# Projection by query tiles in four bursts with the copies on ScalarE, and the bias applied to the input by GpSimd

## The edit

The projection of a sequence is cut into four query tiles, one after each of the places (step, tile of scores) in `PROJ`. Each takes its own turn in the ring, and ScalarE takes each out with a plain copy. VectorE adds no bias any more. Instead GpSimd forms bias times gate and adds the product to x, sequence by sequence, in the first part (the last two in attention steps), so that out = (x + bias * g) + a @ w_proj * g. GpSimd's two last operations for a sequence move from step 0 to step 2, and the store from step 1 to step 3. The last sequence is multiplied by the gate straight from PSUM.

```diff
+PROJ = ((0, 9), (1, 9), (2, 6), (2, 9))
...
-                if k_ == 9 and g_ == 0:
-                    ITEMS.append(("proj", g_, 0))
+                if (g_, k_) in PROJ:
+                    ITEMS.append(("proj", g_, k_))
...
-                if g == 0 and (not isinstance(b, int) or b >= 2):
+                if g == 2 and (not isinstance(b, int) or 2 <= b < B) or g == 0 and isinstance(b, int) and b == B:
                     finish(b - 2)
+                if isinstance(b, int) and (b, g) in ((0, 2), (1, 0)):
+                    bias_gate(B - 2 + b)
...
+            def bias_gate(b):
+                wait(pool, g_stored, b + 1)
+                wait(pool, x_biased, b)
+                nc.gpsimd.tensor_tensor(bg[:, :, :], gate_all[:, bass.ds(b * TB, TB), :],
+                                        bias[:, :].rearrange("p (o d) -> p o d", o=1).broadcast_to([P, TB, D]),
+                                        ALU.mult).then_inc(bg_ready, 1)
+                wait(pool, bg_ready, b + 1)
+                x = x_all[:, bass.ds(b * TB, TB), :]
+                nc.gpsimd.tensor_tensor(x, x, bg[:, :, :], ALU.add).then_inc(x_biased, 1)
...
             with pool.Fori(1, B - 2) as b:
                 low_parts(b)
+                bias_gate(b - 1)
...
+            def copy_projected(b, u, src):
+                wait(act, proj_done, b * TB + u + 1)
+                wait(act, f_ready, b)
+                nc.scalar.activation(sS[:, u, :], src[:, u * P:(u + 1) * P], ACT.Copy).then_inc(s_ready, 1)
...
+                    if (g, k) == (2, 6) and (not isinstance(b, int) or 2 <= b < B):
+                        copy_projected(b - 2, 2, at("proj", 2, 6))
...
+                if (g, 9) in PROJ and (not isinstance(b, int) or 2 <= b < B):
+                    copy_projected(b - 2, PROJ.index((g, 9)), at("proj", g, 9))
+                if g == 0 and isinstance(b, int) and b == B:
+                    for u in range(TB):
+                        copy_projected(b - 2, u, at("proj", 0, 9))
...
-            def projected(b, src, dst):
-                wait(dve, proj_done, b + 1)
-                nc.vector.tensor_tensor(dst, src.rearrange("p (t d) -> p t d", t=TB),
-                                        bias[:, :].rearrange("p (o d) -> p o d", o=1).broadcast_to([P, TB, D]),
-                                        ALU.add).then_inc(s_ready, 1)
...
-                    if t == 4 and g == 0 and (later or b >= 2):
-                        wait(dve, f_ready, b - 2)
-                        projected(b - 2, at("proj", 0), sS[:, :, :])
...
-            projected(B - 1, m_ps[1][:, 1, :], s_last)
-            dve.wait_ge(s_ready, B)
-            nc.vector.tensor_tensor(s_last, s_last, gate_all[:, NT - TB:NT, :], ALU.mult).then_inc(sg_last, 1)
+            dve.wait_ge(proj_done, TB * B)
+            nc.vector.tensor_tensor(s_last, m_ps[1][:, 1, :].rearrange("p (t d) -> p t d", t=TB),
+                                    gate_all[:, NT - TB:NT, :], ALU.mult).then_inc(sg_last, 1)
...
-            def project(b, src, dst):
-                for u in range(TB):
-                    for c in range(TB):
-                        last = nc.tensor.matmul(dst[32 * c:32 * c + 32, u * P:(u + 1) * P],
-                                                src[:, u * P + 32 * c:u * P + 32 * c + 32], wp[:, :], start=True, stop=True)
+            def project(src, dst, u):
+                for c in range(TB):
+                    last = nc.tensor.matmul(dst[32 * c:32 * c + 32, u * P:(u + 1) * P],
+                                            src[:, u * P + 32 * c:u * P + 32 * c + 32], wp[:, :], start=True, stop=True)
                 last.then_inc(proj_done, 1)
...
                 values(b, g - 1, 2)
+                projection(b, g, 6)
...
                 values(b, g - 1, 1)
                 values(b, g - 1, 3)
-                if g == 0 and (not isinstance(b, int) or 2 <= b < B):
-                    projection(b)
+                projection(b, g, 9)
```

More of the change, by code:

```diff
@@ L87, in attn_ffn_block @@
         x_all = sb("x_all", [P, NT, D])
+        bg = sb("bg", [P, TB, D])
         gate_all = sb("gate_all", [P, NT, D])
@@ L153, in attn_ffn_block @@
             sem("shift_chain"), sem("msp_ready"), sem("mt_done"), sem("mt_copied"))
+        bg_ready, x_biased = sem("bg_ready"), sem("x_biased")
         sg_last, last_ready = sem("sg_last"), sem("last_ready")
@@ L215, in there @@
                 return not (isinstance(b, int) and b < 0) and exists(b, g + 1)
-            return not isinstance(b, int) or 2 <= b <= B
+            return not isinstance(b, int) or 2 <= b < B or b == B and g == 0
         def emptied(b, item):
@@ L224, in emptied @@
                 return mt_copied, b * NG + g + 2
-            return s_ready, b - 1
+            return s_ready, (b - 2) * TB + PROJ.index((g, k)) + 1
         def wait_free(eng, b, kind, g, k=0):
@@ L352, in step @@
                     write_last_parts(*LAST_WRITES[NG * b + g:NG * b + g + 2])
-                if g == 1 and (not isinstance(b, int) or 2 <= b < B):
+                if g == 3 and (not isinstance(b, int) or 2 <= b < B):
                     store(b - 2)
@@ L485, in step @@
                     divide(b - 1)
-                if g == 0 and (not isinstance(b, int) or b >= 2):
+                if g == 2 and (not isinstance(b, int) or 2 <= b < B) or g == 0 and isinstance(b, int) and b == B:
                     finish(b - 2)
+                if isinstance(b, int) and (b, g) in ((0, 2), (1, 0)):
+                    bias_gate(B - 2 + b)
             def divide(b):
                 wait(pool, spread, b * 16 + 16)
-                wait(pool, proj_done, b)
+                wait(pool, proj_done, b * TB)
                 nc.gpsimd.tensor_tensor(AT[:, :], FT[:, :], SU[:, :], ALU.mult).then_inc(divided, 1)
             def finish(b):
-                wait(pool, s_ready, b + 1)
+                wait(pool, s_ready, b * TB + TB)
                 pool.wait_ge(g_stored, B)
@@ L500, in finish @@
                 wait(pool, sg_ready, b + 1)
+                pool.wait_ge(x_biased, B)
                 nc.gpsimd.tensor_tensor(fo[:, :, :], sS[:, :, :], x_all[:, bass.ds(b * TB, TB), :],
                                         ALU.add).then_inc(f_ready, 1)
+            def bias_gate(b):
[7 more added lines that the diff above has]
+                nc.gpsimd.tensor_tensor(x, x, bg[:, :, :], ALU.add).then_inc(x_biased, 1)
+            pool.wait_ge(consts_in, 9 * 16)
             low_parts(0)
@@ L509, in _ @@
             low_parts(B - 2)
+            bias_gate(B - 3)
             attention_steps(pool, step)
@@ L639, in step @@
                     copy_o(b, 0)
+                if (g, 9) in PROJ and (not isinstance(b, int) or 2 <= b < B):
[3 more added lines that the diff above has]
+                        copy_projected(b - 2, u, at("proj", 0, 9))
             attention_steps(act, step)
             act.wait_ge(ant_done, 1)
-            act.wait_ge(proj_done, B - 1)
+            act.wait_ge(proj_done, TB * (B - 1))
             nc.scalar.activation(AT[:, :], m_ps[1][:, 0, :], ACT.Copy).then_inc(at_copied, 1)
@@ L836, in _ @@
             s_last, f_last = (t[:, :].rearrange("p (t d) -> p t d", t=TB) for t in (SU, FT))
-            projected(B - 1, m_ps[1][:, 1, :], s_last)
-            dve.wait_ge(s_ready, B)
-            nc.vector.tensor_tensor(s_last, s_last, gate_all[:, NT - TB:NT, :], ALU.mult).then_inc(sg_last, 1)
+            dve.wait_ge(proj_done, TB * B)
+            nc.vector.tensor_tensor(s_last, m_ps[1][:, 1, :].rearrange("p (t d) -> p t d", t=TB),
+                                    gate_all[:, NT - TB:NT, :], ALU.mult).then_inc(sg_last, 1)
+            dve.wait_ge(x_biased, B)
             dve.wait_ge(sg_last, 1)
@@ L992, in transpose_back_last, with projection @@
                 last.then_inc(ant_done, 1)
[L994 to L997, removed]
+            def projection(b, g, k):
+                if (g, k) in PROJ and (not isinstance(b, int) or 2 <= b < B):
+                    wait(pe, divided, b - 1)
+                    wait_free(pe, b, "proj", g, k)
+                    project(AT, at("proj", g, k), PROJ.index((g, k)))
             def step(b, g):
                 if g == 0 and isinstance(b, int) and b == B:
-                    projection(b)
+                    pe.wait_ge(divided, B - 1)
+                    wait_free(pe, b, "proj", 0, 9)
+                    for u in range(TB):
+                        project(AT, at("proj", 0, 9), u)
                 max_tile(b, g + 2, 0)
@@ L1057, in _ @@
             pe.wait_ge(at_copied, 1)
-            project(B - 1, AT, m_ps[1][:, 1, :])
+            for u in range(TB):
+                project(AT, m_ps[1][:, 1, :], u)
 def kernel(L0_attn_x, L0_attn_w_qkv, L0_attn_w_proj, L0_attn_b_proj, L0_ffn_w_gate, L0_ffn_w_up, L0_ffn_w_down):
```

## What the kernel has to compute

```python
xn = layernorm(x)
q, k, v = split(xn @ w_qkv); q, k = rope(q), rope(k)
a = softmax(causal(q @ k.T * scale)) @ v          # per head
s = a @ w_proj + b_proj                           # the projection and its bias
h = silu(xn @ w_gate.T / 127) * (xn @ w_up.T / 127)
g = silu(h @ w_down.T / 127)                      # the gate
out = x + s * g
```

## The kernel as it stood

| what | before |
|---|---|
| time, median of 3 | 338.67 us (338.6 to 339.87) |
| profiled execution | 339.77 us, its span 337.8 us |
| TensorE matmul busy | 308.7 us, 91% |
| VectorE busy | 268.9 us, 80% |
| ScalarE busy | 243.8 us, 72% |
| GpSimd busy | 165.2 us, 49% |
| granted clock | 0.983 |

### Profiler output for the unedited kernel

The page is one execution under the profiler, slowest core; times in us unless marked ns, Lnnn a source line. Parts: engine busy times, 40 slices in busy tenths (PEclk is TensorE's granted clock), DMA queues, the critical chain, the costliest instruction groups (busy, mean ns, idle before and its releaser), DMA issues.

```text
span 337.8 us, 10795 instructions
## 1 busy us (share of the span) xinstructions
PE 308.7 (91%) x3445; PEld 159.5 (47%) x3445; DVE 268.9 (80%) x375; ACT 243.8 (72%) x472; POOL 165.2 (49%) x333
## 2 busy tenths in 40 slices
PE   0799999999999889799999999999999999999872
PEld 0455775465564524334454454454454454454231
DVE  3797567598685779798999999999999999997013
ACT  1548656365543879688988988988988998998930
POOL 5000330320332465645477488478577577567560
PEclk9999999999999769999999999999999999999999
DMA  7900078676343464465344344234334334432102
GB/s 214 254 0 0 20 188 191 165 186 175 91 111 78 113 174 111 120 171 155 92 146 118 99 135 138 83 130 130 94 123 131 102 112 131 112 114 81 58 0 63
DMA packets 40001, 39.77 MB, mean 118 GB/s; under 512 B 7926, under 2 KB 29862, under 8 KB 39974
## 3 DMA queue, kind: packets, MB, share of 16 engines
q1 hardware_dynamic: 39222, 38.54, 41.8%
q10 hardware_dynamic: 752, 0.89, 1.0%
HBM read 20.43 MB, written 18.58 MB: 115 GB/s over the span
## 4 chain that ended last, share of the span: by engine, by line
PE 68%; DVE 8%; SPq 8%; issue 6%; DMA 4%; ACT 4%; POOL 1%; DVEq 0%; POOLq 0%; ACTq 0%
PE o_ps L961 16%; PE bank L920 9%; PE m_ps L943 9%; PE bank L865 6%; PE m_ps L939 5%; PE m_ps L892 4%; PE m_ps L884 4%; SPq L322 3%; PE bank L907 2%; PE m_ps L900 2%; PE o_ps L892 2%; PE m_ps L898 2%; DMA KA<-scratch 2%; DVE rmax L720 2%; PE bank L976 2%
## 5 line engine op out<-in xcount | busy, mean ns | idle before, releaser
L629 ACT ACTIVATE PT<-bank 128x512 f32<-128x512 f32 x320 | 167.2, 601 | 21.0 <-PE bank L920 18.0
L481 POOL TENSOR_SCALAR_AFFINE_SELECT PT<-PT 128x512 f32<-128x512 f32 x128 | 80.0, 638 | 58.1 <-ACT PT L629 58.1
L920 PE MATMUL bank<-QA,KA 51*128 51x384 bf16 (+3 forms) x512 | 98.9, 303 | 1.9 <-DMA QA<-mT 0.9
L961 PE MATMUL o_ps<-PT,Vb 128*32 128x512 f32 (+3 forms) x1024 | 89.2, 445 | 0.2 <-ACT ropc L612 0.2
L718 DVE TENSOR_REDUCE rmax<-m_ps 128x2 f32<-128x1024 f32 x64 | 75.4, 1218 | 4.9 <-PE m_ps L943 4.7
L943 PE MATMUL m_ps<-KA,QA 48*128 48x384 bf16 (+3 forms) x512 | 77.6, 301 | 0.0
L720 DVE TENSOR_REDUCE rmax<-m_ps 128x2 f32<-128x768 f32 x64 | 61.0, 953 | 8.9 <-PE m_ps L943 8.4
L431 POOL TENSOR_TENSOR parts<-rest,parts 128x1024 f32 (+1 forms) x8 | 22.7, 2839 | 84.5 <-ACT parts L561 84.5
L939 PE MATMUL m_ps<-fall,pick 64*128 64x128 bf16 (+1 forms) x640 | 57.9, 211 | 4.7 <-DMA KA<-scratch 2.6
L920 PEld LDWEIGHTS bank<-QA,KA 51*128 51x128 bf16 x512 | 38.3, 95 | 41.7 <-ACT PT L629 29.7
L939 PEld LDWEIGHTS m_ps<-fall,pick 64*128 64x128 bf16 x640 | 29.2, 95 | 33.7 <-issue 13.9
(11 more groups left out here) (96 smaller groups left out, 329.4 us busy)
## 6 DMA issues: line engine op xcount, KB each, us to landing
QA<-scratch SPq DMA_DIRECT2D x64, 96.0 KB, 2.6
KA<-scratch SPq DMA_DIRECT2D x64, 96.0 KB, 2.6
stage<-ropc SPq DMA_DIRECT2D x14, 256.0 KB, 2.0
scratch<-parts SPq DMA_DIRECT2D x8, 384.0 KB, 3.9
scratch<-parts SPq DMA_DIRECT2D x16, 192.0 KB, 3.7
scratch<-parts SPq DMA_DIRECT2D x24, 128.0 KB, 2.5
x_all<-in_x SPq DMA_DIRECT2D x4, 512.0 KB, 9.2
scratch<-parts SPq DMA_DIRECT2D x8, 256.0 KB, 3.5
```

What stands on the lines that cost most here:

```text
L481: nc.gpsimd.affine_select(out=blk, in_=blk, compare_op=ALU.is_ge, fill=0.0, base=0, pattern=[[0, GH], [1, P]], channel_multiplier=-1).then ...
L629: nc.scalar.activation(dst, src, ACT.Exp, scale=SCALE).then_inc(exp_done, 1)
L920: last = nc.tensor.matmul(at("exp", g, k)[:, col:col + S - P * j], KA[at_row:at_row + rows, g, h // 2, P * j:P * (j + 1)], QA[at_row:at_ro ...
L961: last = nc.tensor.matmul(bank[O_BANK][32 * c:32 * c + 32, P * j:S], Vb[:, j, half, c, gl, :], PT[:, gg % 2, c, KEY_COL[j]:KEY_COL[j] + S ...
```

## On the chip

The edit cost 1.2% of the run time.

| what | before | after |
|---|---|---|
| time, median of 4 runs each | 338.83 us | 343.24 us (343.04 to 343.6) |
| profiled span | 337.8 us | 341.4 us |
| VectorE busy | 268.9 us | 265.2 us |
| ScalarE busy | 243.8 us | 249.6 us |
| GpSimd busy | 165.2 us | 185.4 us |

The kernel is slower: after over before is 1.0116, 95% interval 1.0081 to 1.0151. Forecast was 336.6 us. The profiled execution of the kernel before took 339.77 us, above its median, so the two spans differ by 3.6 us where the medians differ by 4.4 us.

A forecast was written before the change was run, and what follows sets the result against it. VectorE was taken as nearest to its limit in the attention (23.99 us busy of 25). From 338.67 us, 1.4 in the loop and 0.7 at the end came off, giving 336.6 us, range 334.2 to 339.2.

The forecast's parts named there:

- GpSimd's product and sum fall into idle time of the first part: First part of the kernel: bias times gate and its sum on GpSimd were given no cost in the forecast.
- The gain in the loop: Attention loop, sequences b = 2 to 7: net gain of 0.23 us per sequence, 1.4 us over six.
- 0.93 us saved in the projecting step: Projecting step takes 7.13 us against 6.20 for a plain one; saving it gives at most 5.6 us in six sequences.
- 0.7 us given back: Per sequence in the loop: the four small bursts on TensorE lose 0.7 us of the saving.
- the wait of 0.51 us: Projecting step: VectorE's wait for TensorE's 1.06 us burst, most of the 0.93 us beyond the 0.69 us bias addition.
- 0.2, 0.2 and 0.3 us: Attention steps: 0.2 us lost for each of three bursts at step ends, 0.1 us for the one in the middle.
- The single burst and copy: Four per sequence: about 0.27 us of TensorE for each small burst, 0.27 us of ScalarE for each copy.
- The 0.7 us at the end: Very end of the kernel: one VectorE operation of 0.69 us leaves the path, taking 0.7 us off.
- The way named for a slower end: Ring of three: exp tiles wait for late ScalarE copies, 0.4 us per burst, 4.0 us in six; 342.0 us; slower 0.14.

The follow-up runs named there:

- GpSimd's products alone: The kernel before with GpSimd's product and sum for all eight sequences at the change's places, VectorE still adding the bias; 345.16 us, ratio 1.0173.

## Looking back

### Why the prediction was wrong

Forecast was 336.6 us, 0.6% less than before; measured were 343.24 us against 338.83.

**The step that failed** is the sentence "GpSimd's product and sum fall into idle time of the first part", which priced them at nothing. GpSimd's busy share in that part (none to six tenths of a slice) shows the idle time; its order decides whether the work falls into it. Seven of the eight jobs cost nothing that shows: the span with all eight in the kernel before was 342.9 us, with a single one 342.7. That single one does not fall into idle time: in GpSimd's loop the product of a sequence stands behind the low parts of the next one, and at the loop's end the next thing in line is the split of the first group's maxima, which TensorE needs to go on. Two operations of 1.26 us there moved the split from 101.78 to 103.78 us, TensorE stood idle for 2.88 us (0.21 before), and its next matmuls ran with a clock of 0.53 over 3.3 us, 1.99 us for what had taken 1.12. Together this cost 4.36 us between 101.6 and 116.0 us, 2.66 by the wait and 1.66 by the half speed. **That is the main cause of the outcome, and two runs show it from both sides: one such job alone, put into the kernel before at this place, gave 1.0146 of its time (1.0073 to 1.0219), and the change with nothing but the two lines of GpSimd's loop exchanged gave 0.9934 (0.9903 to 0.9965) where the change as made gave 1.0116.**

That GpSimd does not pass one instruction by another is what the Trainium skill says of its queue (TensorE: Matmul & The Clock Gate, the table at its head: a strict first-in, first-out queue for ScalarE, VectorE and GpSimd). The trace agrees: the last maxima of the first group were there when VectorE's reduction ended at 76.59 us, and the split began only at 103.78 us, behind the sum.

The half-speed matmuls are the second part of the price. Read inside a stretch, the granted clock stands at 1.00 or at 0.50 of 2.4 GHz, and it fell behind the stretch in which TensorE had 1.06 us of work in 4.20 us, where the kernel before had 3.63 us and stayed at 1.00. The Trainium skill (TensorE: Matmul & The Clock Gate, Part 1, What's actually happening) has the clock set by how busy TensorE has been recently, and names half rate and full rate as the two states to be seen; the windows of this stretch agree.

**The gain in the loop was right in kind and too small.** Forecast were 0.93 us saved in the projecting step, 0.7 us given back, 0.23 us net. Measured, step by step: the step that had held VectorE's addition fell from 7.14 to 6.32 us (-0.82, with its own small burst in it), the next two grew by 0.22 and 0.26 us (6.09 to 6.31 and 6.27 to 6.53), and the fourth lost 0.09 us. The net is 0.43 us in this sequence, 2.8 us from the first projecting step to the last, where 1.4 us had been forecast. Of the 0.93 us to be saved, the bursts gave back about 0.12, 0.22 and 0.26 us where 0.2, 0.2 and 0.3 us had been reckoned, and the fourth step took nothing. The 0.93 us were also split wrongly: the addition of 0.69 us and the wait of 0.51 us make 1.20, so part of that wait was not extra time. In the last sequence, where VectorE has no maxima left to gain on, the forecast lacked a loss of 0.62 us up to the first transposes of its sums. It comes with the four bursts and copies: with the lines exchanged it was 0.61 us, without any product of bias and gate 0.69, and with GpSimd's products alone none (17.19 us, 17.20 before).

The single burst and copy were priced a little low, at 0.27 us each. A timeline of one of them in the kernel after:

```profile
231.48 0.40 PE L1000 MATMUL bank<-wp,ropc 128*32 128x128 f32 x8
...
232.31 0.29 ACT L630 ACTIVATE rops<-bank 128x128 f32<-128x128 f32 x1
```

The burst took 0.40 us, more than a quarter of the 1.06 us of the whole; the copies took 0.27 to 0.31 us.

**The 0.7 us at the end** is there but did not arrive. With the bias product left out altogether and the last projection at full speed, the end took 5.64 us against 6.36 before. In the change as made, that projection ran at half speed, 1.93 us for 1.08, and the end took 6.56 us. With the two lines exchanged it took 1.80 us and the end 6.42, so the wait at 102 us is not what slows it; why the clock falls there stays open.

**Luck.** With the two lines exchanged the ratio is 0.9934, and the forecast of 336.6 us for 338.67 is 0.9939. That closeness is partly luck, for misses cancelled: in that trace the loop gained 2.75 us where 1.4 had been forecast, the last sequence lost 0.61 that nobody had counted, and the 0.7 us at the end did not arrive.

**The way named for a slower end** was the wrong one: late copies in the ring of three banks, 0.67 us a sequence, 342.0 us. The size came close by chance, but the loop got faster, and the projection alone, without any product of bias and gate, ran in 0.9960 of the time before (0.9924 to 0.9997).

**Still open.** The change as made also lost 1.89 us between 116 us and the first projecting step, in a step that took 9.20 us in place of 6.72, where the clock was 0.57 from 146 to 154 us. With the single job it was 0.79 in that window; in the kernel before and with the lines exchanged 1.00; with the projection alone 0.96, but 0.76 from 140 to 146 us. Up to the first projecting step the single job cost 0.17 us, all eight jobs in the kernel before 0.37, and the exchanged lines gained 0.41. So the exchange removes this loss, but the late job alone does not make it. Ahead of that stretch TensorE waits for a transfer of the split rows of K, 1.91 us in the kernel before and 1.85 us after, and then for the shift rows, 0.18 and 0.26 us; the waits are alike, the clock behind them is not, and these runs do not settle why. A run that keeps TensorE busy there was not tried.

### What to carry to other kernels

Idle time of an engine is worth something only at a place in its order: before moving work to an engine that is half idle, look at what it does next and who waits for that. Work belongs ahead of the instruction on which the engine waits anyway, not behind it, and at the last round of a loop the next thing in line is another than inside. A short wait of TensorE can cost more than its length (here 2.66 us of wait and 1.66 us of half speed behind it), so read the granted clock in the windows behind it.

### What the runs showed of the hardware

A product on GpSimd and an addition on VectorE that both read SBUF twice kept each other waiting. Timeline of the kernel after:

```profile
72.25 2.13 POOL L436 TENSOR_TENSOR parts<-rest,parts 128x1024 f32 x1 [7.53 <-ACT parts L582]
...
72.83 2.63 DVE L784 TENSOR_TENSOR roped<-ropc,rops 128x1024 f32<-128x1024 f32 x1
...
74.34 2.25 POOL L515 TENSOR_TENSOR bg<-gate_all,bias 128x512 f32<-128x512 f32 x1
```

The addition of line 784 takes 1.22 us elsewhere and took 2.63 us here, beside GpSimd's low parts, and the product of line 515, 1.26 us elsewhere, took 2.25 us beside it. Whichever began first was not held up: the low parts, first here, took 2.13 us, and 3.15 us where the addition began first (97.98 and 98.03 us). The Trainium skill has this in SBUF — State Buffer, section SBUF: two separate sides: VectorE and GpSimd share a pair of ports, and whichever starts first, a VectorE operation with two SBUF inputs or a GpSimd operation that reads SBUF, has it for its whole instruction while the other waits. The trace agrees. It has next to no part in the loss: the same addition took 2.50 us in the kernel before, beside the same low parts, and VectorE's lead on the kernel before shrank by 0.12 us over the clash, from 0.77 us (71.64 and 72.41 us) to 0.65 us (75.38 and 76.03 us).
